# Attention ring of a fused attention and ternary feed-forward kernel: transposes of probabilities and token rows on TensorE, rows loaded once, queries by 256 tokens, weight pieces contiguous

### What does this kernel compute?

```python
# x: (32, 2048, 1024) f32
def attn(x, Wq, Wk, Wv):
    Q, K, V = x @ Wq, x @ Wk, x @ Wv
    w = einsum('bte,bse->bts', Q, K) / sqrt(1024)
    w = softmax(where(causal, w, -inf))
    return w @ V

def bit_linear(x, w):
    # rows of x to 8 bits by their maximum, w to -1, 0, 1 by its mean magnitude
    return act_quant(x) @ weight_quant(w).T

def ffn(x, w1, conv_w, conv_b, w2):            # hidden width 4096
    h = bit_linear(x, w1)
    h = silu(depthwise_conv1d(h, conv_w, conv_b))   # 3 taps along the tokens
    return bit_linear(h, w2)

x = layernorm(x + attn(x, Wq, Wk, Wv))
x = layernorm(x + ffn(x, w1, conv_w, conv_b, w2))
```

### Which lines change?

TensorE now makes both transposes, as further units of the ring. An X unit transposes a token tile four tiles ahead, from rows that were loaded for the residual and that VectorE casts to bf16; a P unit transposes up to 8 blocks of probabilities. ScalarE copies each result out of PSUM. The transposed input and its loads, and the transposing DMA of the probabilities, are gone; XT becomes six blocks of 512 tokens, and rows are held in eight buffers. Queries are projected in blocks of 256 tokens, 32 products 256 wide in a tile in place of 16 products 512 wide. The 64 weight pieces are spread over 41 tiles instead of 33, and the host lays each out as 128 rows of 8 KB. At the start Wv is loaded first, and M is computed through the two ring banks. Buffers, and the early loads of the feed-forward stage, move accordingly. The diff, cut:

```diff
-EARLY = 51
+AHEAD = 4
+EARLY = 52
+EARLY2 = 61
...
-def ring_units(t):
-
-    units = [("V", t, h) for h in range(2)]
-    if t // 4 + 1 < NU:
-        units += [("Q", t // 4 + 1, 2 * (t % 4) + k) for k in range(2)]
-    return units
+def head_units():
+
+    return ([("X", t, 0) for t in range(AHEAD)]
+            + [("V", t, h) for h in range(2) for t in range(AHEAD)]
+            + [("M", h, i) for h in range(2) for i in range(ND)]
+            + [("Q", 0, k) for k in range(4)])
+
+
+def values_of(t):
+    return [("V", t, h) for h in range(2)] if AHEAD <= t < NT else []
+
+
+def inner_units(t):
+
+    p = [("P", t - 1, g) for g in range((t - 1) % NTS // 8 + 1)] if t else []
+    v = values_of(t) if t % NTS else []
+    x = [("X", t + AHEAD, 0)] if t + AHEAD < NT else []
+    mixed = [u for pair in itertools.zip_longest(p, v) for u in pair if u]
+    return mixed + x
+
+
+def outer_units(t):
+
+    b = t // 2 + 1
+    return (([] if t % NTS else values_of(t))
+            + ([("Q", b, 2 * (t % 2) + k) for k in range(2)] if 2 * b < NT else []))
 
 
...
-    tiles = [t for t in range(3 * NTS) if t % NTS >= 5]
+    tiles = [t for t in range(NT - 7) if t % NTS >= 4]
     out = {t: [] for t in range(NT)}
     for n, step in enumerate(steps):
-        out[tiles[n // 2]].append(step)
+        out[tiles[n * len(tiles) // len(steps)]].append(step)
...
-    d_w1t = dram("w1t", [D, HID], F32, "ExternalInput")
-    d_w2t = dram("w2t", [HID, D], F32, "ExternalInput")
+    d_w1t = dram("w1t", [NP, 128, 2048], F32, "ExternalInput")
+    d_w2t = dram("w2t", [NP, 128, 2048], F32, "ExternalInput")
...
-    XT = [at(f"XT{k}", ND * T, BF16, (oA, oB)[k]) for k in range(2)]
+    XT = [at(f"XT{k}", ND * 512, BF16, oA + 8192 * k) for k in range(6)]
     WkS = at("WkS", ND * D, BF16, oB)
+    Pb = at("Pb", T, BF16, oB)
+    PT = at("PT", T, BF16, oB + 4096)
+    ytmp = at("ytmp", D, F32, oB + 8192)
+    xq2 = [at(f"xq2{k}", D, BF16, oB + 12288 + 2048 * k) for k in range(2)]
     stage = [at(f"stage{k}", 2048, F32, oC + 8192 * k) for k in range(2)]
-    mbc = at("mbc", 128, F32, oC + 16384)
     w8 = [at(f"w8{k}", 2048, F8, oW + 2048 * k) for k in range(2)]
     M = at("M", ND * D, BF16, oD)
     Wv = at("Wv", ND * D, BF16, oD + 16384)
     WqS = at("WqS", ND * D, BF16, oD + 32768)
-    QT = [at(f"QT{k}", ND * 512, BF16, oD + 32768 + 8192 * k) for k in range(2)]
+    QT = [at(f"QT{k}", ND * 256, BF16, oD + 32768 + 4096 * k) for k in range(2)]
+    xb = [at(f"xb{k}", D, BF16, oD + 40960 + 2048 * k) for k in range(2)]
+    mbc = at("mbc", 128, F32, oD + 45056)
     V = at("V", NTS * D, BF16, oD + 49152)
-    Pb = [at(f"Pb{k}", T, BF16, oE + 4096 * k) for k in range(2)]
-    PT = [at(f"PT{k}", T, BF16, oE + 8192 + 4096 * k) for k in range(2)]
-    xres = [at(f"xres{k}", D, F32, oE + 16384 + 4096 * k) for k in range(2)]
-    x2b = [at(f"x2b{k}", D, F32, oE + 24576 + 4096 * k) for k in range(2)]
-    ytmp = at("ytmp", D, F32, oE + 32768)
-    xq2 = [at(f"xq2{k}", D, BF16, oE + 36864 + 2048 * k) for k in range(2)]
-
...
-            def transpose_p(t):
-                w.wait_ge(S["aS"], t + 1)
-                if t >= 2:
-                    w.wait_ge(S["pA"], t - 1)
-                n = t % NTS + 1
-                e.dma_start_transpose(
-                    PT[t % 2][:, 0:128 * n].rearrange("p (c q) -> p c q", q=128),
-                    Pb[t % 2][:, 0:128 * n]).then_inc(slot("pt", t)[0], 16)
 
...
+            for t in range(7):
+                load_xres(t)
             for t in range(NT):
-                transpose_p(t)
                 if t >= 2:
                     store_x2(t - 2)
-                if t + 1 < NT:
-                    load_xres(t + 1)
+                if t + 7 < NT:
+                    load_xres(t + 7)
                 if t == EARLY:
                     w.wait_ge(S["pS"], 3 * NTS + 1)
+                    load_tokens(0)
+                    load_tokens(1)
+                if t == EARLY2:
                     w.wait_ge(S["vTern"], 96)
...
-            def load_xt(s, b):
-                e.dma_start(
-                    XT[s % 2][:, :].rearrange(s3, e=T)[:, :, b * 512:(b + 1) * 512],
-                    d_xt[:, s * T + b * 512:s * T + (b + 1) * 512].rearrange(w3, p=128)
-                ).then_inc(slot("xt", s * 4 + b)[0], 16)
-
+            for h in range(2):
+                e.dma_start(Wv[:, :].rearrange(s3, e=D)[:, :, h * 512:(h + 1) * 512],
+                            d_wv[:, h * 512:(h + 1) * 512].rearrange(w3, p=128)
+                            ).then_inc(DS["wv"][h], 16)
             e.dma_start(WqS[:, :].rearrange(s3, e=D), d_wq.rearrange(w3, p=128)
                         ).then_inc(DS["wq"][0], 16)
             for h in range(2):
                 e.dma_start(WkS[:, :].rearrange(s3, e=D)[:, :, h * 512:(h + 1) * 512],
                             d_wk[:, h * 512:(h + 1) * 512].rearrange(w3, p=128)
                             ).then_inc(DS["wk"][h], 16)
-            load_xt(0, 0)
-            e.dma_start(Wv[:, :].rearrange(s3, e=D), d_wv.rearrange(w3, p=128)
-                        ).then_inc(DS["wv"][0], 16)
-            load_xt(0, 1)
...
-                if second:
-                    src = d_w2t[p * 256:(p + 1) * 256, :].rearrange("(g p) e -> p g e", p=128)
-                    dst = stage[k % 2][:, :].rearrange("p (g e) -> p g e", e=D)
-                else:
-                    src = d_w1t[:, p * 256:(p + 1) * 256].rearrange("(c p) h -> p c h", p=128)
-                    dst = stage[k % 2][:, :].rearrange("p (c h) -> p c h", h=256)
-                e.dma_start(dst, src).then_inc(slot("pl", k)[0], 16)
+                e.dma_start(stage[k % 2][:, :], (d_w2t if second else d_w1t)[p]
+                            ).then_inc(slot("pl", k)[0], 16)
 
...
-                    s, i = divmod(t, NTS)
-                    if s == 0 and i == 1:
-                        w.wait_ge(S["pHead"], 2 * ND)
-                        for b in range(4):
-                            load_xt(1, b)
-                    elif i == 1 and s + 1 < NSEQ:
-                        w.wait_ge(S["pS"], 16 * s + 1)
-                        for b in range(4):
-                            load_xt(s + 1, b)
...
             def v_unit(t, h, b):
-                s, i = divmod(t, NTS)
-                w.wait_ge(*slot("xt", s * 4 + i // 4))
-                w.wait_ge(DS["wv"][0], 16)
+                w.wait_ge(*tokens_of(t))
+                w.wait_ge(DS["wv"][h], 16)
                 for cd in range(ND):
-                    mm = e.matmul(bank(b), XT[s % 2][:, cd * T + i * 128:cd * T + (i + 1) * 128],
+                    mm = e.matmul(bank(b), xt(t * 128, cd, 128),
                                   Wv[:, cd * D + h * 512:cd * D + (h + 1) * 512],
                                   start=(cd == 0), stop=(cd == ND - 1))
                 return mm
 
-            def q_unit(g, ce, b):
-                s, j = divmod(g, 4)
-                w.wait_ge(*slot("xt", g))
-                for cd in range(ND):
-                    mm = e.matmul(bank(b), M[:, cd * D + ce * 128:cd * D + (ce + 1) * 128],
-                                  XT[s % 2][:, cd * T + j * 512:cd * T + (j + 1) * 512],
-                                  start=(cd == 0), stop=(cd == ND - 1))
-                return mm
-
-            for n in range(2 * ND):
-                h, i = divmod(n, ND)
-                if n >= 4:
-                    w.wait_ge(S["aHead"], n - 3)
+            def m_unit(h, i, b):
                 w.wait_ge(DS["wq"][0], 16)
                 w.wait_ge(DS["wk"][h], 16)
                 for ce in range(ND):
-                    mm = e.matmul(bank(n % 4), WqS[:, ce * D + i * 128:ce * D + (i + 1) * 128],
+                    mm = e.matmul(bank(b), WqS[:, ce * D + i * 128:ce * D + (i + 1) * 128],
                                   WkS[:, ce * D + h * 512:ce * D + (h + 1) * 512],
                                   start=(ce == 0), stop=(ce == ND - 1))
-                mm.then_inc(S["pHead"], 1)
-            w.wait_ge(S["aHead"], 2 * ND)
-            for ce in range(ND):
-                if ce >= 4:
-                    w.wait_ge(S["aHead"], 2 * ND + ce - 3)
-                q_unit(0, ce, ce % 4).then_inc(S["pHead"], 1)
+                return mm
+
+            def q_unit(g, k, b):
+                w.wait_ge(*tokens_of(2 * g + 1))
+                w.wait_ge(*evicted(("M", 1, ND - 1)))
+                for j in range(2):
+                    ce = 2 * k + j
+                    for cd in range(ND):
+                        mm = e.matmul(bank(b)[:, j * 256:(j + 1) * 256],
+                                      M[:, cd * D + ce * 128:cd * D + (ce + 1) * 128],
+                                      xt(g * 256, cd, 256),
+                                      start=(cd == 0), stop=(cd == ND - 1))
+                return mm
+
+            def x_unit(t, b):
+                w.wait_ge(S["vC"], t + 1)
+                for cd in range(ND):
```

(191 more changed lines are left out.)

44 lines of the change are left out of this document (18 added, 26 removed).

### What does the profiler show before the change?

The page is one execution under the profiler, slowest core; times in us unless marked ns, Lnnn a source line. Parts: engine busy times, 40 slices in busy tenths (PEclk is TensorE's granted clock), DMA queues, the critical chain, the costliest instruction groups (busy, mean ns, idle before and its releaser), DMA issues.

```text
span 3415.9 us, 42851 instructions; the slowest of 8 cores (3289.4 to 3415.9 us)
## 1 busy us (share of the span) xinstructions
PE 2838.8 (83%) x13120; PEld 1278.6 (37%) x13120; DVE 2183.3 (64%) x2752; ACT 1482.7 (43%) x1842; POOL 892.4 (26%) x1345
## 2 busy tenths in 40 slices
PE   6656654367856776798899999999999999999997
PEld 2222222123322333343344444444444444444443
DVE  0322153254434664357988988888888888898880
ACT  2233212013413223224555665666566656565563
POOL 1111011011101110001344443444344443443331
PEclk9878877678978998899999999999999999999999
DMA  9999999999998999883356465656565655556446
GB/s 139 112 125 142 111 125 77 114 159 172 144 126 146 191 166 123 103 105 74 108 147 162 156 166 164 164 154 168 162 176 145 173 159 172 153 161 165 152 129 182
DMA packets 343778, 492.89 MB, mean 144 GB/s; under 512 B 163024, under 2 KB 181712, under 8 KB 343552
## 3 DMA queue, kind: packets, MB, share of 16 engines
q1 hardware_dynamic: 293376, 357.89, 52.1%
q0 software_dynamic: 50176, 132.27, 24.7%
HBM read 386.20 MB, written 92.31 MB: 140 GB/s over the span
## 4 chain that ended last, share of the span: by engine, by line
PE 52%; DMA 26%; DVE 9%; issue 6%; SPq 3%; ACT 2%; POOL 1%; another core or an unknown queue 0%; DVEq 0%; ACTq 0%; POOLq 0%
PE ps L653 22%; PE ps L618 20%; DMA stage<-w1t 10%; DMA PT<-Pb 6%; DMA stage<-w2t 6%; PE ps L582 3%; PE ps L535 2%; PE ps L567 2%; PE ps L526 2%; DVE HI L872 1%; DVE H L837 1%; DMA x_s<-x2b 1%; SPq L284 1%; DVE hs L814 1%; DVE H L831 1%
## 5 line engine op out<-in xcount | busy, mean ns | idle before, releaser
L618 PE MATMUL ps<-XQ,w1r 128*128 128x512 bf16 x4096 | 931.3, 381 | 25.8 <-DVE hs L814 25.8
L653 PE MATMUL ps<-w2r,HQ 128*128 128x512 fp8e4 x4096 | 930.9, 380 | 13.9 <-ACT ob L1008 13.3
L582 PE MATMUL ps<-V,PT 128*128 128x512 bf16 x1088 | 311.7, 452 | 419.6 <-DMA PT<-Pb 419.4
L968 ACT ACTIVATE H<-H,convb,tapw 128x512 f32<-128x512 f32 x512 | 388.7, 806 | 595.7 <-DVE H L837 595.4
L618 PEld LDWEIGHTS ps<-XQ,w1r 128*128 128x128 fp8e4 x4096 | 400.9, 98 | 508.5 <-issue 36.4
L653 PEld LDWEIGHTS ps<-w2r,HQ 128*128 128x128 bf16 x4096 | 399.0, 98 | 504.4 <-issue 35.2
L814 DVE TENSOR_TENSOR hs<-ps,sxb 128x1024 f32<-128x1024 f32 x256 | 313.1, 1223 | 191.2 <-PE ps L618 184.8
L831 DVE SCALAR_TENSOR_TENSOR H<-hs,tapa 128x512 f32<-128x512 f32 x512 | 360.9, 747 | 0.6 <-issue 0.6
L837 DVE SCALAR_TENSOR_TENSOR H<-hs,tapb,H 128x512 f32<-128x512 f32 x512 | 361.0, 748 | 0.0
L463 POOL COPY hs<-carry 128x4 f32<-128x4 f32 x256 | 204.3, 798 | 595.2 <-DVE H L837 541.8
L582 PEld LDWEIGHTS ps<-V,PT 128*128 128x128 bf16 x1088 | 118.1, 111 | 598.0 <-issue 516.6
(11 more groups left out here) (97 smaller groups left out, 2078.4 us busy)
## 6 DMA issues: line engine op xcount, KB each, us to landing
w2r<-w2q_s SPq DMA_DIRECT2D x256, 512.0 KB, 3.9
w1r<-w1q_s SPq DMA_DIRECT2D x256, 256.0 KB, 2.8
xres<-x SPq DMA_DIRECT2D x64, 512.0 KB
x_s<-x2b SPq DMA_DIRECT2D x64, 512.0 KB, 13.8
stage<-w1t POOLq DMA_DIRECT2D x32, 1024.0 KB, 23.8
stage<-w2t POOLq DMA_DIRECT2D x32, 1024.0 KB, 16.7
ob<-x_s POOLq DMA_DIRECT2D x64, 512.0 KB, 7.1
y<-ob SPq DMA_DIRECT2D x64, 512.0 KB, 5.6
```

The costliest lines, as they stand in the source:

```text
L582: mm = e.matmul(bank(4 + h), PT[t % 2][:, c * 128:(c + 1) * 128], V[:, c * D + h * 512:c * D + (h + 1) * 512], start=(c == 0), stop=(c == i))
L618: mm = e.matmul(bank(2 * half + c), w1r[n % 6][:, cd * 256 + c * 128:cd * 256 + (c + 1) * 128], XQ[u % 2][:, cd * 512:(cd + 1) * 512], sta ...
L653: mm = e.matmul(bank(4 + 2 * q + h), HQ[:, k * 512 + tok:k * 512 + tok + 128], w2r[m % 4][:, c * D + h * 512:c * D + (h + 1) * 512], start ...
L968: e.activation(hslot(2 * P + c), hslot(2 * P + c), AF.Silu, bias=convb[:, ch:ch + 1], scale=tapw[:, ch:ch + 1]).then_inc(S["aSilu"], 1)
```

### How fast was the old version?

| what | value |
|---|---|
| time, median of 3 runs | 3509.95 us (3442.34 to 3517.35) |
| the profiled execution's own time | 3417.46 us |
| its span (slowest core) | 3415.9 us; cores 3289.4 to 3415.9 us |
| PE, VectorE, ScalarE, GpSimd busy | 2838.8 (83%), 2183.3 (64%), 1482.7 (43%), 892.4 us (26%) |
| DMA packets | 343778, 163024 of them under 512 B; 492.89 MB |
| chain of waits, by engine | PE 52%, DMA 26%, DVE 9%, issue 6% |
| chain of waits, DMA lines | stage<-w1t 10%, PT<-Pb 6%, stage<-w2t 6%, x_s<-x2b 1% |
| stage change (first matmul of the first layer in the chain) | 1537.14 us |

### Faster or slower?

Change in run time: -4.8%.

The changed kernel is faster: 0.9515 of the time before, 95% interval 0.9463 to 0.9566. The profiled execution took 3277.55 us, against 3417.46 us before. The forecast was 3010 us.

The account below looks back on a forecast made before the run. It took DMA to bound the 1537 us attention stage; without the transposing DMA, TensorE's 981 us, waits of 30 and 30 us and a head of about 85 us give about 1130, with feed-forward's 1879 us 3010 us, range 2930 to 3150.

Parts of the forecast that it names:

- 419 us wait of the values product: Attention stage: TensorE's largest wait, for the transposed probabilities, 419 us; the change removes the transposing DMA behind it.
- the dense pattern of the last tiles: Attention stage: TensorE busy 84 of 85 us at full clock once the last weight pieces are in, expected from the start.
- Its sum: Attention stage: TensorE's products and transposes, 981 us, plus query waits, other waits and the head; about 1130 us, from 1537.
- waits between engines: Attention stage: 30 us for queries copied out before their scores, 30 us for the ring's banks and VectorE.
- The terms of TensorE at full clock: Attention stage: V 207 us, queries 217, values 235, scores about 240, new transposes 82; together 981 us.
- 0.08 was put: Attention stage, behind the head: 1024 new transposes of 128 columns on TensorE at 0.08 us each, 82 us.
- The copies of the queries: Attention stage: each query block copied out right before its scores, 32 waits of 0.93 us, 30 us.
- The head ends: Start of the attention stage: 12 MB of weights must arrive before M is done; about 85 us instead of 73.
- The feed-forward stage: After the attention stage: stays at 1879 us.
- Contiguous weight pieces: Weight loads of the attention stage: rows become 8 KB, part of the reason to expect dense tiles; no size given.
- The forecast of over 2% faster: Whole kernel: faster by over 2%, chance 0.96; within 2% 0.02, slower by over 2% 0.02.

### Why the prediction had the direction right and the size wrong

**The main cause.** The forecast was 3010 us and the changed kernel took 3265 to 3278 us: the attention stage went on waiting for DMA transfers that the change leaves in place, above all the loads of the 64 weight pieces of 1 MB. The change took out one of several waits that overlapped. The stage went from 1537 to 1409 us. In the changed kernel the loads from w1t and w2t hold 44.9% of the chain of waits behind the head (the start of the stage, until the first queries are there), 592 us; in two later traces of it, 38% and 37%. With all but two of these loads left out and the engines' work kept, the stage ended at 1251 us in place of 1410, and the kernel took 3121 us against 3291 on the same chip. So 159 of the 279 us by which the stage was misjudged are shown to be the weight loads'. The rest is not shown by a run.

**The step that failed.** The prediction saw full DMA engines and a 419 us wait of the values product for the transposing DMA, and concluded that with this DMA and the transposed input gone the dense pattern of the last tiles would hold from the start. Its sum had terms for TensorE and for waits between engines, and none for the transfers that stay. Behind the head these were 160 MB of 193 MB. The sum foresaw 1130 us for the stage, 279 less than measured, and so 1045 us behind the head, which would have needed 153 GB/s; the kernel before had moved 132 GB/s in the mean, and the changed one moved 121. Leaving out the weight loads gives back 159 us. In what remains, the store of the residual rows (85 us), the mean's way through DRAM (62 us) and the first piece (35 us) stand in the chain.

The dense pattern itself gave a hint of this. In the stretch that it was read from, 1452 to 1537 us of the kernel before, TensorE was busy 84 of 85 us although the transposing DMA still ran; its transfers landed in 8.7 us in the median, and there was no weight load:

```profile
PT<-Pb SPq DMA_TRANSPOSE x5, 8.7
```

The loads of the transposed input were over there too, but those of the weights are the ones that the change keeps. It is a hint and no proof: the 172 us ahead of that stretch, also without weight loads, had TensorE busy only 127 us, with the transposing DMA and waits of the queue of the row transfers in the chain.

**The 419 us were not 419 us of path.** A wait of one engine says what came last, not what comes next. In the chain before, the transposing DMA held 203 us behind the head. With it alone taken away, the kernel before took 3352 to 3361 us in place of 3494 to 3537, ratio 0.946, and TensorE waited instead 307 us for ScalarE's and 106 us for VectorE's steps, while the weight loads and the residual store held 53% of the chain. With the contiguous weight pieces as well it took 0.941 of the time, beside 0.935 for the whole change on the same chip, and the intervals overlap. So the gain of the change is, as far as these runs resolve, that of the missing transposing DMA and of the layout.

**The terms of TensorE at full clock were right or a little high.** The eight transposes of a token tile start at 614.68 us and the next product at 615.12 us, as TensorE's timeline of the changed kernel has it:

```profile
614.68 0.61 PE L573 MATMUL ps<-identB,xb 128*128 128x128 bf16 x8
615.12 1.24 PE L628 MATMUL ps<-V,PT 128*128 128x512 bf16 x5
```

That is 0.44 us for eight, 0.055 us each, where 0.08 was put. Where TensorE is dense, 32 query products 256 wide take 3.49 us, as 16 of 512 did with 3.45. The copies of the queries are waited for 32 times, 30.5 us in all, as forecast with 30. The head ends at about 90 us, forecast at 85. The feed-forward stage took 1867 us, forecast 1879. The full clock, which the sum took from the dense tiles, did not hold: behind the head TensorE was busy 1023 us at a mean granted clock of 0.90, where the sum had 981 us. Without weight loads it was 992 us at 0.95, and in the stretch from 512 to 683 us of that run TensorE is busy 158 of 171 us at 0.99. Whether the whole stage would come down to the forecast 1130 us with all transfers out of the way no run shows; without the weight loads it is 1251.

**Contiguous weight pieces** were counted on for a faster flow without a figure. They are worth about 2%: with the old layout the changed kernel took 3353 to 3387 us, beside 3284 to 3322 for the changed kernel with each load issued as soon as its buffer is free, which by itself changed nothing that these runs resolve. How the layout gives this is open. Between the two kernels the median landing of the w1 pieces fell from 23.8 to 17.3 us and that of the w2 pieces rose from 16.7 to 19.5, but this is not the layout's work: with the old layout in the changed kernel the two are 15.2 and 18.9 us, and with the new layout in the kernel before 23.2 and 20.8. The Trainium skill ("Perfetto Trace Analysis", section "Identifying the Most-Contended Engine") warns that the occupancy of the 16 DMA engines misleads. This trace agrees: the engines' share fell from 1.05 to 0.78 between the two kernels while the rate fell too.

**The range** of 2930 to 3150 us did not allow for this case, although the trace of the kernel before had the figures: 24.3% and 13.3% of its chain behind the head were the weight loads, against 13.9% for the transposing DMA (10%, 6% and 6% over the whole span). By this estimate, even a chain without the transposing DMA would have kept 1537 - 203 = 1334 us of stage, about 3210 us in all. The forecast of over 2% faster, with a chance of 0.96, came true, but at 5% and not at the some 12% that 3010 us would have been.

**What stays open:** why the transfers are this slow in the attention stage. With a quarter of the weight bytes the DMA engines were still 92% busy between 130 and 340 us, at 92 GB/s, the stage ended at 1306 us and the loads still held 24% of the chain behind the head; and with only two pieces loaded, these landed after 24 and 34 us. The feed-forward stage moves 162 GB/s with 58%. Issuing each weight load as soon as its buffer is free changed nothing (stage end 1416 us, 3284 to 3322 us in all), so the loads do not merely come too late behind the pieces before them. All these kernels have two staging buffers; whether with a third the landing would be hidden, whatever its length, was not tried, and neither were shorter or reordered row transfers. Of the 279 us by which the stage was misjudged some 120 are explained by no run; the order of the engines' steps may have a part in them.

### What carries over to other kernels?

When a stage waits for transfers, make its sum of transfers as well: the bytes that stay, divided by the forecast time, are a rate, and a rate that the stage has not shown before (here 153 GB/s against 132) is a warning. It is no proof, as the mean rate also falls when there is less to move: without the weight loads it was 82 GB/s in a shorter stage. Look at what is absent from a dense stretch before taking it as the pattern of the whole. Expect of a wait that is taken away its share of the chain at the most, and look for the next one in line in the same chain. Even that share can be far too much: the weight loads held some 507 to 592 us of it and gave back 159. A row of waits for copies out of PSUM with few and very long entries (27 us for a 1 us copy) can be a transfer's wait handed on by an engine that works in fixed order: the row of 89 us fell to 16.5 us with the weight loads gone. Remove the suspected transfer before redesigning the buffers.

### What did the runs show of the hardware?

The DMA engines can be nearly full at low rates. Between 130 and 340 us they were 98% busy at 140 GB/s in the changed kernel and 92% busy at 92 GB/s with a quarter of the weight bytes; in the feed-forward stage it was 58% at 162 GB/s. A 1 MB load landed after 5.9 to 29.2 us within one execution. Eight 128x128 bf16 transposes on TensorE, back to back, took 0.44 us. TensorE's granted clock, as a mean over the attention stage behind the head, was the higher the fewer gaps there were: 0.84 before, 0.90 after the change, 0.95 with no weight loads, where 1.00 is the 2.4 GHz level. V's 16 products, 512 wide, took 3.45 us at 1.00.
